# Splitting the experts' first-layer products, dropping a zero product per value group, and zero products at the start, in a fused mixture-of-experts and attention kernel

### What is the reference?

```
# block 0: softmax attention to the context, then three experts and a gate
nx = layer_norm(x) * gamma + beta
weights = softmax((nx @ Wq) @ (context @ Wk).T * 128 ** -0.5)
evidence = weights @ (context @ Wv)
combined = concat([nx, evidence, cond])                    # 3 x 128 columns
router_probs = softmax(combined @ router_W + router_b)     # 3 experts
h = silu(combined @ e_w1 + e_b1)                           # 3 experts x 256 columns
routed = sum((h @ e_w2 + e_b2) * router_probs)
g = sigmoid(silu(combined @ gate_w1 + gate_b1) @ gate_w2 + gate_b2)
x = x + g * (routed @ out_w + out_b)
# block 1: a transformer layer with 16 heads of 8 columns
x = x + gate_msa * self_attention(modulate(layer_norm(x)))     # 512 x 512 scores a head
x = x + cross_attention(layer_norm(x) * g2 + b2, context)      # 512 x 77 scores a head
x = x + gate_mlp * mlp(modulate(layer_norm(x)))                # 128 -> 512 -> 128, gelu
```

### What was edited?

It has four parts.

The stage `hidden` is cut in two. `hidden_x:b.c` does the product with `nT`, and for the first chunk of a sequence it waits for the weights and for `nT`; `hidden:b.c` keeps the product with the evidence, and for the first chunk it waits for the evidence. The table gives `hidden_x` places of its own.

The zero product at the head of a self group goes. In its place the first `weigh` of the group (`kt == 0 and r == 0`) writes with `start`, in each of the four strips; all others accumulate.

At the start PE writes products of zeros (512 columns each) into bank 5, which nothing else uses yet: six before it waits for the first weights, three behind `kT0`, two before each of the two transposes. VectorE sets the zero column first, and a new semaphore `zero_set` tells of it.

The table is new. Its first lines before and after, and the places further on that the text speaks of, are in the diff. The interleaving of `max`, `exp` and `weigh` from `max:16` on differs by a few places.

```diff
 ORDER = """
-scores:0 bias:0 scores_norm:0 scores_T:0 scores:1 evidence:0 bias:1 route:0 route_norm:0 hidden:0.0 scores_norm:1
-scores_T:1 hidden:0.1 hidden:0.2 hidden:0.3 weights:0 weights:1 weights:2 expert_bias:0 fold:0 hidden:0.4 hidden:0.5
-expert:0.0 hidden:0.6 evidence:1 gate:0 expert:0.1 route:1 expert:0.2 fold:1 expert:0.3 gated:0 hidden:1.0
-hidden:1.1 stats:1.0 route_norm:1 apply:1.0 hidden:1.2 hidden:1.3 norm_T:1.0 add_bias:self.1 keys:0 add_bias:self.0
-queries:0 send_keys:0 expert_bias:1 send_queries:0 load_keys:0.0 load_queries:0 load_queries:1 hidden:1.4 hidden:1.5
-weights:3 values:0 hidden:1.6 gate:1 expert:1.0 expert:1.1 expert:1.2 expert:1.3 gated:1 max:0 context_parts:0 max:1
-max:2 load_keys:0.1 max:3 max_split:self.0.0.0 max_T:self.0.0.0 stats:1.1 max:4 apply:1.1 max:5 rows:self.0.0.0
-max:6 norm_T:1.1 keys:1 max:7 queries:1 max:8 max_split:self.0.0.1 max:9 values:1 max:10 max_T:self.0.0.1 load_exp:0
-rows:self.0.0.1 send_keys:1 send_queries:1 load_keys:1.0 max:11 load_queries:2 max:12 exp:self.0.0.0.0 max:13
-exp:self.0.0.1.0 max:14 max:15 exp:self.0.0.2.0 weigh:self.0.0.0.0 exp:self.0.0.0.1 exp:self.0.0.3.0
-max_split:self.0.1 max:16 weigh:self.0.0.1.0 max_T:self.0.1 max:17 exp:self.0.0.1.1 rows:self.0.1 weigh:self.0.0.0.1
...
-values_T:cross.3.0 weigh:cross.3.1.0.0 weigh:cross.3.1.0.1 keep:cross.3.1 norm_T:3.2 values_T:cross.3.1
-heads_T:cross.3 project:cross.3 add_bias:mlp.2 stats:3.3 mlp_up:2.0 mlp_up:2.1 apply:3.3 add_bias:mlp.3 norm_T:3.3
-mlp_up:3.0 mlp_up:3.1 mlp_down:2 mlp_down:3
+scores:0 hidden_x:0.0 scores:1 hidden_x:0.1 scores_norm:0 hidden_x:0.2 scores_T:0 bias:0 scores_norm:1 bias:1
+evidence:0 hidden_x:0.3 route:0 route_norm:0 hidden:0.0 hidden:0.1 hidden:0.2 weights:0 hidden:0.3 hidden_x:0.4
+weights:1 hidden:0.4 scores_T:1 expert_bias:0 weights:2 hidden_x:0.5 fold:0 fold:1 hidden_x:0.6 hidden:0.5
+hidden:0.6 evidence:1 route:1 expert:0.0 expert:0.1 gate:0 expert:0.2 expert:0.3 gated:0 hidden_x:1.0 stats:1.0
+add_bias:self.1 hidden:1.0 hidden_x:1.1 hidden:1.1 apply:1.0 hidden_x:1.2 hidden:1.2 hidden_x:1.3 norm_T:1.0 keys:0
+send_keys:0 queries:0 send_queries:0 load_keys:0.0 load_queries:0 hidden_x:1.4 route_norm:1 hidden_x:1.5
+load_keys:0.1 hidden:1.3 load_queries:1 hidden:1.4 hidden_x:1.6 weights:3 values:0 expert_bias:1 hidden:1.5
+hidden:1.6 expert:1.0 context_parts:0 expert:1.1 gate:1 expert:1.2 expert:1.3 gated:1 max:0 max:1 max:2 max:3
+max_split:self.0.0.0 add_bias:self.0 max_T:self.0.0.0 stats:1.1 max:4 apply:1.1 max:5 rows:self.0.0.0 max:6
+norm_T:1.1 max:7 keys:1 max_split:self.0.0.1 max:8 max:9 load_exp:0 exp:self.0.0.0.0 max:10 max_T:self.0.0.1
+send_keys:1 max:11 exp:self.0.0.1.0 values:1 max:12 max:13 weigh:self.0.0.0.0 exp:self.0.0.2.0 rows:self.0.0.1
+max:14 max:15 load_keys:1.0 queries:1 exp:self.0.0.0.1 max:16 exp:self.0.0.3.0 exp:self.0.0.1.1 send_queries:1
...
+values_T:cross.3.0 exp:cross.3.1.0.1 weigh:cross.3.1.0.0 weigh:cross.3.1.0.1 keep:cross.3.1 values_T:cross.3.1
+heads_T:cross.3 project:cross.3 stats:3.3 norm_T:3.2 apply:3.3 mlp_up:2.0 norm_T:3.3 mlp_up:2.1 mlp_up:3.0
+add_bias:mlp.3 mlp_up:3.1 mlp_down:2 mlp_down:3
 """
...
+        WARM_BANK = HID0 + 3
+        START_WARM = (6, 3, 2, 2)
...
+            nc.vector.memset(zero16[:, :], 0.0).then_inc(zero_set, 1)
             for b in range(B):
                 own(nc.vector.memset(attn0[b][:, :, L:LP], 0.0))
...
-            own(nc.vector.memset(zero16[:, :], 0.0))
             norm_stats(0, 0)
...
+            def keep_warm(bank, n):
+
+                claim(bank)
+                for _ in range(n):
+                    mm(ps[:, bank, :], spread(zero16[:, :]), zero16[:, :].to_broadcast([P, T]))
+
+            pe.wait_ge(zero_set, 1)
+            keep_warm(WARM_BANK, START_WARM[0])
             pe.wait_ge(early_in, 16)
             product("kT0", lambda bank: mm(ps[:, bank, 0:B * L], w("w_early", "Wk"), ctxT))
+            keep_warm(WARM_BANK, START_WARM[1])
             pe.wait_ge(con_sb, made("kT0"))
...
             for b in range(B):
+                keep_warm(WARM_BANK, START_WARM[2 + b])
                 transpose_normed(0, b)
...
-            def hidden_layer(b, c):
+            def hidden_input(b, c):
                 bank = HID0 + c % 4
+                if c == 0:
+                    pe.wait_ge(hidden_in, 16)
+                    pe.wait_ge(nT_ready, b + 1)
                 claim(bank)
                 mm(ps[:, bank, :], hidden_w(c, 0), nT[b][:, :], stop=False)
+
+            def hidden_evidence(b, c):
+                bank = HID0 + c % 4
+                if c == 0:
+                    pe.wait_ge(ev_ready, b + 1)
                 mm(ps[:, bank, :], hidden_w(c, 1), evT[b], start=False).then_inc(hid_raw, 1)
                 read_by(bank, hid_ready, HC * b + c + 1)
...
                     claim(PVB)
-                    if kind == "self":
-
-                        mm(ps[:, PVB, :], spread(zero16[:, :]), zero16[:, :].to_broadcast([P, T]), stop=False)
...
-                        last = mm(out_, V[b][:, kt, VS * h:VS * h + 32], probs[:, s % UNITS, j, :], start=False,
+                        last = mm(out_, V[b][:, kt, VS * h:VS * h + 32], probs[:, s % UNITS, j, :], start=kt == 0 and r == 0,
                                   stop=final)
```

More of the change, by code:

```diff
@@ new lines @@
+exp:self.1.0.3.1 norm_T:2.0 max:36 exp:self.1.1.0.0 max:37 query:0 exp:self.1.1.0.1 max:38 load_cross:0
+weigh:self.1.0.2.0 add_bias:cross.0 weigh:self.1.0.2.1 weigh:self.1.0.3.0 weigh:self.1.0.3.1 exp:self.1.1.1.0
+keep:self.1.0 max:39 max:40 exp:self.1.1.1.1 max_split:self.2.0 weigh:self.1.1.0.0 exp:self.1.1.2.0 max:41
+weigh:self.1.1.0.1 max:42 max_T:self.2.0 weigh:self.1.1.1.0 max:43 exp:self.1.1.2.1 max:44 exp:self.1.1.3.0
+rows:self.2.0 values_T:self.1.0 exp:self.1.1.3.1 max:45 weigh:self.1.1.1.1 exp:self.2.0.0.0 weigh:self.1.1.2.0
@@ new lines @@
+exp:cross.0.0.0.0 norm_T:2.1 max:51 exp:cross.0.0.0.1 query:1 weigh:self.2.0.2.1 weigh:self.2.0.3.0
+exp:cross.0.1.0.0 load_cross:1 weigh:self.2.0.3.1 keep:self.2.0 max:52 exp:cross.0.1.0.1 weigh:cross.0.0.0.0
+values_T:self.2.0 exp:self.2.1.0.0 max:53 exp:self.2.1.0.1 weigh:cross.0.0.0.1 keep:cross.0.0 exp:self.2.1.1.0
+max:54 exp:self.2.1.1.1 weigh:cross.0.1.0.0 max:55 add_bias:cross.1 values_T:cross.0.0 weigh:cross.0.1.0.1
+keep:cross.0.1 max_split:self.3.0 max:56 cross_max:1.0 weigh:self.2.1.0.0 max_T:self.3.0 rows:self.3.0
@@ new lines @@
+exp:self.2.1.2.0 max:57 exp:self.2.1.2.1 cross_max:1.1 values_T:cross.0.1 cross_max:1.2 cross_max:1.3
+max_split:cross.1.0 heads_T:cross.0 weigh:self.2.1.0.1 exp:self.2.1.3.0 max:58 exp:self.2.1.3.1 max_T:cross.1.0
+weigh:self.2.1.1.0 max:59 exp:self.3.0.0.0 weigh:self.2.1.1.1 weigh:self.2.1.2.0 project:cross.0 weigh:self.2.1.2.1
+rows:cross.1.0 exp:self.3.0.0.1 stats:3.0 apply:3.0 weigh:self.2.1.3.0 exp:self.3.0.1.0 max:60 exp:self.3.0.1.1
+weigh:self.2.1.3.1 max:61 exp:self.3.0.2.0 max:62 norm_T:3.0 max:63 max_split:self.3.1 mlp_up:0.0 mlp_up:0.1
@@ new lines @@
+keep:self.2.1 add_bias:mlp.0 max_T:self.3.1 exp:self.3.0.2.1 values_T:self.2.1 weigh:self.3.0.0.0 weigh:self.3.0.0.1
+rows:self.3.1 heads_T:self.2 exp:self.3.0.3.0 weigh:self.3.0.1.0 project:self.2 stats:2.2 weigh:self.3.0.1.1
+weigh:self.3.0.2.0 exp:self.3.0.3.1 exp:cross.1.1.0.0 apply:2.2 norm_T:2.2 weigh:self.3.0.2.1 exp:cross.1.1.0.1
+weigh:self.3.0.3.0 exp:cross.1.0.0.0 query:2 exp:cross.1.0.0.1 weigh:self.3.0.3.1 exp:self.3.1.0.0 mlp_down:0
+keep:self.3.0 weigh:cross.1.1.0.0 exp:self.3.1.0.1 weigh:cross.1.1.0.1 values_T:self.3.0 keep:cross.1.1 load_cross:2
@@ new lines @@
+exp:cross.2.1.0.0 project:self.3 exp:cross.2.1.0.1 add_bias:mlp.1 norm_T:3.1 weigh:cross.2.1.0.0 stats:2.3
+weigh:cross.2.1.0.1 keep:cross.2.1 apply:2.3 add_bias:cross.3 rows:cross.2.0 norm_T:2.3 query:3 values_T:cross.2.1
+exp:cross.2.0.0.0 load_cross:3 weigh:cross.2.0.0.0 exp:cross.2.0.0.1 weigh:cross.2.0.0.1 keep:cross.2.0 mlp_up:1.0
+mlp_up:1.1 values_T:cross.2.0 cross_max:3.0 cross_max:3.1 cross_max:3.2 cross_max:3.3 max_split:cross.3.0
+max_T:cross.3.0 rows:cross.3.0 heads_T:cross.2 mlp_down:1 exp:cross.3.0.0.0 project:cross.2 stats:3.2
@@ L334, in stages_in @@
                     at = (tiles.index(at[0:4]), at[4])
-                elif name in ("cross_max", "expert", "hidden", "stats", "apply", "norm_T", "mlp_up", "load_keys"):
+                elif name in ("cross_max", "expert", "hidden", "stats", "apply", "norm_T", "mlp_up", "load_keys", "warm",
+                              "hidden_x"):
                     at = tuple(at)
```

66 lines of the change are left out of this document (28 added, 38 removed).

### Where does the old version spend its time?

How to read it: one execution, slowest core, us unless ns; L and a number is a source line. 1 busy time by engine, 2 the same in 40 slices (tenths; PEclk the granted TensorE clock), 3 DMA queues, 4 the chain that set the end, 5 groups by cost and what they waited for, 6 DMA issues and landing times.

```text
span 310.9 us, 4809 instructions
## 1 busy us (share of the span) xinstructions
PE 259.0 (83%) x1804; PEld 144.4 (46%) x1804; DVE 173.3 (56%) x387; ACT 148.9 (48%) x274; POOL 46.1 (15%) x58
## 2 busy tenths in 40 slices
PE   3779988988557799897989899899899975778786
PEld 2665647446402343343434434354445543457356
DVE  6744224752894878776977874797432534052221
ACT  1213214443002466764855658648877643524442
POOL 1300391183012800000100001001010002000110
PEclk9999999999955789999999999999999997556759
DMA  6969930006440165100021000300002100300000
GB/s 179 407 100 193 175 64 0 2 28 172 149 134 2 47 173 142 50 4 2 0 61 44 2 6 15 91 4 5 2 2 71 51 3 4 98 3 21 2 0 34
DMA packets 15460, 19.72 MB, mean 63 GB/s; under 512 B 3237, under 2 KB 13477, under 8 KB 14445
## 3 DMA queue, kind: packets, MB, share of 16 engines
q1 hardware_dynamic: 15437, 19.42, 23.6%
HBM read 16.19 MB, written 3.03 MB: 62 GB/s over the span
## 4 chain that ended last, share of the span: by engine, by line
PE 47%; ACT 9%; DVE 9%; issue 4%; POOL 0%; ACTq 0%; DVEq 0%; POOLq 0%
PE ps L1141 42%; ACT region L745 6%; DVE neg_max L1019 3%; PE ps L1414 3%; DVE neg_max L1028 2%; ACT pv_sb L754 1%; PE ps L1169 1%; ACT nT L648 1%; PE ps L1425 1%; DVE normed L844 1%; PE ps L1353 1%; DVE max_parts L1047 1%; ACT L745 0%; POOL rstd L542 0%; DVE max_parts L1045 0%
## 5 line engine op out<-in xcount | busy, mean ns | idle before, releaser
L745 ACT ACTIVATE region<-ps 128x512 f32<-128x512 f32 (+1 forms) x160 | 86.7, 595 | 43.5 <-PE ps L1141 42.2
L1019 DVE TENSOR_REDUCE neg_max<-ps 128x2 f32<-128x1024 f32 x64 | 76.5, 1220 | 23.6 <-PE ps L1141 23.0
L1141 PE MATMUL ps<-k_room,Qs 128*128 128x512 bf16 x128 | 41.1, 412 | 6.5 <-DVE neg_max L1019 5.6
L1141 PE MATMUL ps<-Qs,k_room 128*128 128x256 bf16 x256 | 42.5, 279 | 4.1 <-ACT region L745 2.5
L542 POOL TENSOR_TENSOR rstd<-var_eps,minus_half 128x2 f32<-128x2 f32 (+1 forms) x12 | 9.7, 811 | 211.6 <-DVE var_eps L833 211.6
L1141 PE MATMUL ps<-region,V 128*32 128x256 f32 x512 | 39.5, 390 | 0.0
L1141 PEld LDWEIGHTS ps<-Qs,k_room 128*128 128x128 bf16 x256 | 20.2, 99 | 28.7 <-ACT region L745 17.0
L1141 PEld LDWEIGHTS ps<-k_room,Qs 128*128 128x128 bf16 x128 | 10.9, 102 | 21.4 <-issue 9.8
L678 ACT ACTIVATE region<-ps,hidden_b 128x512 f32<-128x512 f32 x14 | 9.5, 686 | 21.0 <-PE ps L1141 21.0
L1028 DVE TENSOR_REDUCE neg_max<-ps 128x8 f32<-128x616 f32 x16 | 12.2, 794 | 12.7 <-PE ps L1141 12.5
L1141 PEld LDWEIGHTS ps<-region,V 128*32 128x32 f32 x512 | 10.8, 108 | 17.2 <-issue 11.7
(11 more groups left out here) (159 smaller groups left out, 338.0 us busy)
## 6 DMA issues: line engine op xcount, KB each, us to landing
Qs<-q_scr SPq DMA_DIRECT2D x24, 192.0 KB
k_room<-k_scr SPq DMA_DIRECT2D x4, 576.0 KB
k_room<-in_pad SPq DMA_DIRECT2D x2, 896.0 KB
Qs<-in_pad SPq DMA_DIRECT2D x4, 448.0 KB
q_scr<-q_parts SPq DMA_DIRECT2D x8, 192.0 KB, 2.1
region<-in_w_hidden SPq DMA_DIRECT2D x1, 1344.0 KB, 9.4
w_attn<-in_w_attn SPq DMA_DIRECT2D x1, 896.0 KB, 14.1
k_scr<-k_parts SPq DMA_DIRECT2D x2, 384.0 KB, 2.5
```

The source lines that it names most:

```text
L745: nc.scalar.activation(probs[0:rows_, s % UNITS, j0:j0 + CT // 2, :], ps[0:rows_, EXP0 + e % 2, :].rearrange("p (j n) -> p j n", n=TU), AC ...
L1019: nc.vector.tensor_reduce(neg_max[:, b, t, h:h + MH], ps[:, bank:bank + MH, :], axis=AX, op=ALU.max, negate=True).then_inc(max_read, 1)
L1141: return nc.tensor.matmul(out, lhsT, rhs, start=start, stop=stop)
```

### How fast was the old version?

| | us |
|---|---|
| median of 3 runs | 314.41 |
| lowest and highest run | 312.88, 314.87 |
| the profiled execution, whole | 312.69 |
| its span, first to last instruction | 310.9 |
| PE busy | 259.0 (83%) |
| DVE busy | 173.3 (56%) |
| ACT busy | 148.9 (48%) |
| POOL busy | 46.1 (15%) |

### Faster or slower?

Faster: a run takes 5.0% less time than it did.

The changed kernel takes 295.66 us (median of 4 runs, 293.91 to 297.41); the kernel before, on the same chip, 313.64. The ratio is 0.9495, interval 0.9427 to 0.9563: some 16 to 18 us less, where 12.7 were forecast. The profiled execution took 295.85 with a span of 294.1.

| point | before | after | lead | forecast |
|---|---|---|---|---|
| first maximum | 84.10 | 75.61 | 8.5 | 7.5 |
| `max:16` | 116.12 | 99.62 | 16.5 | 13.0 |
| `max:17` | 117.26 | 103.06 | 14.2 | |
| last maximum | 218.99 | 202.12 | 16.9 | |
| last output on VectorE | 308.30 | 291.51 | 16.8 | 12.7 |

The account below looks back on a forecast made before the run. PE work was taken to bound the head and 112 to 261, VectorE the maxima from 82 to 112, a chain the end. 7.5 + 4.0 + 1.7 - 0.5 = 12.7 us gained gave 301 us, range 295 to 309.

Parts of the forecast that it names:

- a better middle, near 295: Case that the stretch after the maxima gains more than forecast, time near 295 us; chance 0.03.
- The head: Start to first evidence half: x halves in the softmax wait and clock raised by zeros put PE 7.5 us ahead.
- rival (a): Early clock not held: lead 3 to 5.5 instead of 7.5, near 304 us; chance 0.22 together with (d).
- rest of the head: From first evidence half to first maximum: same work less what was done ahead, lead stays 7.5, first maximum at 76.6.
- The zeros: Zero products around the first products: cost nothing, worth 0 to 2 us themselves, 3 to 7.5 with clock and filling together.
- The maxima: First unit's maxima, 82 to 112: new order brings `max:16` 26.5 us after first maximum, before 32.0; 4.0 taken, between 0 and 6.
- The zero products: Heads of self groups: eight zero products go, 0.21 us each where PE binds, 1.7 us gained, between 0 and 3.
- The middle: Rest of the table from 116 on: same exps and weighings within two, so 0 us, from -3 to +3.
- the tail, -0.5: Very end: `norm_T:3.2` behind `project:cross.3`, so `mlp_up:2.0` no longer fills the last norm's wait; 0.5 us longer, -1 to +3.
- rival (c): Slower: middle loses full clock through new waits, 0.39 per us at the lower level; 45 us give 318; chance 0.06.
- (b): Rival: the lead is spent in the maxima, where DVE binds from 82 to 112; 306 to 309 us; chance 0.17.
- (d): Rival: zeros start late and hold the first product, x halves wait for weights; 303 to 305; chance 0.22 with rival (a).

Follow-up runs that it names:

- the tail's run: Changed kernel with zero products put into 13 of PE's waits in the last units, from norm_T:2.3 on; 290.57 us, ratio 0.9296.
- the run of head and tail: Changed kernel with more start zeros (6, 3, 7, 7), zeros ahead of scores_T:0 and bias:1, and zeros in the last units' waits; 287.17 us, ratio 0.9178.

### Why was the prediction right, and by which of its steps?

The time lies in the range but at its low end: 297 to 304 had the chance of 0.52, and "a better middle, near 295" only 0.03. From the starts in the two traces the terms are: head 8.5 (forecast 7.5), first maximum to `max:17` 5.7 (4.0), zero products up to the last maximum 1.0 (1.7), what else changed between `max:17` and the last maximum 1.6 (0), tail -0.1 (-0.5); together 16.8 at the last output, not 12.7. The main parts worked as the prediction said; that the sum stayed in the range is in part luck.

*The head, 7.5 forecast, 8.5 measured: right by two errors that cancel.* The x halves ahead of the softmax do what was said: with them back in place the lead falls to 1.6. But the clock that the zeros raised was not held. In this trace it was up by 3.65 (the first product takes 0.53, not 0.88) and lost by 10.84 (transposes 1.11), so PE was through with `hidden:0.0` at 25.71 with three x halves more done: 28.61 - 25.71 + 2.57 = 5.5, the very figure of rival (a). By the prediction's own sign (transposes near 10.9 still at 1.1) it was wrong here. In the five other traces with the same head those transposes do take 0.66; there the granted clock falls later, between 18.5 and 20.4, so the first three x halves run fast (two passes in 1.06 to 1.13, not 1.99), and in four of the five the first evidence halves run slowly (4.71 in the tail's run). Where the clock did hold (more start zeros), `scores_T:0` came at 17.29 and `hidden:0.0` was done at 23.41, against 17.6 and 23.7 forecast: the walk was sound, the clock under it not. The second error is the *rest of the head*, put at nothing. There PE had these waits before:

```profile
37.06 1.02 PE L1141 MATMUL ps<-silu_cond,w_attn 128*128 128x2 f32 x8 [0.40 <-DVE e_out_w L941]
39.61 0.71 PE L1141 MATMUL ps<-w_attn,w_early 128*128 128x128 f32 x4 [0.53 <-DVE ada_cols L950]
44.58 1.58 PE L1141 MATMUL ps<-e_out_w,region 128*128 128x128 f32 x12 [0.82 <-issue]
49.51 1.13 PE L1141 MATMUL ps<-w_out,region 128*128 128x128 f32 x8 [0.78 <-ACT region L661]
...
70.70 1.16 PE L1141 MATMUL ps<-w_attn,nT 128*128 128x128 f32 x8 [0.36 <-ACT kcf L701]
```

Of these five after has a single one, of 0.78. With `gate:1`'s 0.84, which went as forecast, and the norm's wait, longer by 0.80 (forecast 0.86), that is some 2.1 of the 3.0 by which the lead grows from there to the first maximum; the rest I have not traced.

*The zeros, costless and worth 0 to 2.* That they cost nothing held: at 0.46 each the six end at 3.67, and the first product, at 3.65, is not late. What the forecast took for a bf16 pass, half of an fp32 pass of its width, the runs show. Seven zeros in a row at the lower level (the run with zeros in the tail), seven at full clock (the run of head and tail), and two fp32 passes at the lower level in before:

```profile
257.32 3.13 PE L1148 MATMUL ps<-zero 128*128 128x512 bf16 x7
```

```profile
255.33 1.70 PE L1148 MATMUL ps<-zero 128*128 128x512 bf16 x7
```

```profile
26.90 1.91 PE L1141 MATMUL ps<-region 128*128 128x512 f32 x2
```

A zero lasts 0.63 at the lower level and 0.38 at full clock, so the seven follow each other by 0.42 and by 0.22; the fp32 passes by 0.86 (two from 26.90 to 28.61), at full clock by 0.43 (two from 29.24 to 30.10). So 0.43 for a zero at the lower level was right, and 0.76 was not. Their worth in the changed kernel stays open: 0.7 us by the medians on one chip, 2 by the ratios, with overlapping intervals. Alone in the kernel before they give 2.5 to 5.1, more than I allowed.

*The maxima, 4.0 forecast: mis-sized.* First max to `max:16` takes 24.0 instead of 32.0, where I had 26.5, and VectorE's rows say why: the waits for PE are 1.19, not 2.9, and four maxima in a row take 4.62, 1.16 each, not 1.22. My 4.0 was less than even the 5.5 of that count; the discount for the slow `keys:1`, which stood in the 2.9 already, was wrong, since the clock there gives 0.9 at most. Some comes back at the split behind `max:16`, which the count to `max:16` had left out: to `max:17` the gain is 5.7, and 5.5 of it goes with the order. From first to last maximum the stretch shortens from 134.9 to 126.5, 8.4 us.

*The zero products, 1.7 forecast:* 1.04 up to the last maximum, 0.17 each where I had 0.21; some 1.4 for all eight (an estimate).

*The middle, 0, and the tail, -0.5.* The middle kept the full clock (0.99 from 102 to 245), so rival (c) did not occur. But 0 was too low: from `max:17` to the last maximum before takes 101.73, the changed kernel with the zero products put back 100.10. The 1.6 us go with the table's order further on; no run shows which steps of it. Last maximum to last output takes 89.39, before 89.31: -0.1. Between executions this differs by more than that (87.87 with the zero products back).

Rivals (b) and (d) fell: the lead was not spent in the maxima, and the zeros started at 0.93. What the first rise of the clock is worth, the start zeros alone in the kernel before show best: 0.8 to 1.6% of its time (ratio 0.9879). What the zeros in the waits of head and tail give is more: the ratio falls from 0.9425 and 0.9495 to 0.9178 and 0.9213, 2 to 3% of the time of the kernel before. Most of that stands in the tail (0.9296 with zeros there alone, and a granted clock of 0.95 where after has 0.71), so it is not the first rise but clock lost again later.

### What carries over to other kernels?

Work that can run without the result that everyone waits for is worth cutting off and putting into that wait; then follow the lead through the waits further on, since some shrink by themselves. In a stretch with PE far from full, look at which instruction on PE stands ahead of the one that VectorE waits for: the new order around two slow products (one behind the maximum that had waited for it, one behind all of the first sixteen) gave 5.5 us, the zero products removed 1.0. Read the clock from the durations of equal instructions (here 0.66 and 1.11 us for the same four transposes), and where PE waits with nothing to do on the path that sets the end, products of zeros into a free bank can pay (4 to 6.6 us in the tail here). They can also cost, where they run at the lower clock and the next product is ready before they end (1.6 us at the transposes of the run of head and tail). And judge such a step by many runs: one trace each gave first maxima 6.2 us apart (73.31 and 79.51) where the medians are 0.5 apart.
